# Attention paced more slowly beside the FFN, eight rooms for down outputs, x loads first, k spilled once

**Profile.** How to read it: one execution, slowest core, us unless ns; L and a number is a source line. 1 busy time by engine, 2 the same in 40 slices (tenths; PEclk the granted TensorE clock), 3 DMA queues, 4 the chain that set the end, 5 groups by cost and what they waited for, 6 DMA issues and landing times.

```text
span 3138.2 us, 40955 instructions; the slowest of 8 cores (3106.9 to 3138.2 us)
## 1 busy us (share of the span) xinstructions
PE 2984.8 (95%) x14499; PEld 1319.0 (42%) x14784; DVE 2698.6 (86%) x2594; ACT 2147.8 (68%) x2125; POOL 418.6 (13%) x620
## 2 busy tenths in 40 slices
PE   4899999999999999999999999999998999999999
PEld 2344444444444444444444444444443444444444
DVE  4788998999999999999999999999998898998101
ACT  3688888888888888888787878785554455445101
POOL 0011111010001010111010101011221222222111
PEclk9888999999999999999999999999999999999999
DMA  7667687455555555454444444458889889889864
GB/s 196 208 191 218 214 237 206 126 140 144 132 138 136 153 141 148 128 135 111 124 116 120 111 121 114 122 163 260 241 254 317 249 231 306 248 252 287 253 212 150
DMA packets 236632, 576.92 MB, mean 184 GB/s; under 512 B 18448, under 2 KB 125968, under 8 KB 215568
## 3 DMA queue, kind: packets, MB, share of 16 engines
q0 software_dynamic: 88416, 374.92, 44.9%
q1 hardware_dynamic: 147296, 199.26, 19.7%
q10 hardware_dynamic: 720, 0.10, 0.0%
HBM read 229.77 MB, written 90.18 MB: 102 GB/s over the span
## 4 chain that ended last, share of the span: by engine, by line
PE 44%; DVE 30%; issue 15%; DMA 7%; ACT 4%; SPq 1%; DVEq 0%; POOL 0%; ACTq 0%; POOLq 0%
PE pb L971 15%; PE pb L937 12%; PE pb L935 12%; DVE E_b L817 9%; DVE E_b L769 6%; DVE z L789 5%; DVE z L795 3%; DMA E_b<-E_b 2%; PE pb L1005 2%; DMA wring<-wgu_pk 1%; DVE gs L693 1%; DVE z L720 1%; ACT E_b L592 1%; DVE z L801 1%; DVE z L718 1%
## 5 line engine op out<-in xcount | busy, mean ns | idle before, releaser
L937 PE MATMUL pb<-xn,wring 128*128 128x512 bf16 x4095 | 1573.8, 384 | 13.9 <-DMA wring<-wgu_pk 1.6
L935 PE MATMUL pb<-xn,wring 128*128 128x512 bf16 x3902 | 1501.5, 385 | 9.9 <-DMA wring<-wgu_pk 6.8
L592 ACT ACTIVATE E_b<-E_b 128x4096 bf16<-128x4096 bf16 x256 | 925.0, 3613 | 181.8 <-DVE E_b L778 181.1
L935 PEld LDWEIGHTS pb<-xn,wring 128*128 128x128 bf16 x4096 | 404.6, 99 | 536.1 <-issue 132.1
L769 DVE TENSOR_TENSOR E_b<-qkv 128x4096 bf16<-128x4096 bf16 x256 | 584.9, 2285 | 22.0 <-PE pb L1005 21.8
L937 PEld LDWEIGHTS pb<-xn,wring 128*128 128x128 bf16 x4096 | 405.1, 99 | 444.2 <-issue 39.1
L778 DVE TENSOR_TENSOR E_b<-E_b,smax 128x4096 bf16<-128x4096 bf16 x256 | 585.0, 2285 | 0.1
L817 DVE TENSOR_TENSOR E_b<-E_b,u_b 128x4096 bf16<-128x4096 bf16 x256 | 585.0, 2285 | 0.1
L971 PE MATMUL pb<-xn,wring 128*128 128x512 bf16 x2269 | 513.0, 381 | 2.7
L1085 POOL DMA_DIRECT2D E_b<-E_b x256 | 225.5, 881 | 1485.2 <-DVE E_b L817 1379.0
L971 PE MATMUL pb<-xn,wqkv_b 128*128 128x512 bf16 x1738 | 397.0, 382 | 4.3 <-ACT us L555 2.1
(11 more groups left out here) (61 smaller groups left out, 1779.5 us busy)
## 6 DMA issues: line engine op xcount, KB each, us to landing
E_b<-E_b POOLq DMA_DIRECT2D x256, 512.0 KB, 5.3
wring<-wgu_pk POOLq DMA_DIRECT2D x100, 1024.0 KB, 6.2
wring<-wd_pk POOLq DMA_DIRECT2D x145, 512.0 KB, 5.3
wqkv_b<-wd_pk POOLq DMA_DIRECT2D x111, 512.0 KB, 5.9
fuse_d<-gs SPq DMA_DIRECT2D x128, 256.0 KB, 2.2
xn<-fuse_d SPq DMA_DIRECT2D x16, 2048.0 KB, 11.5
qkv<-qkv_d SPq DMA_DIRECT2D x30, 1024.0 KB, 6.4
fin<-x_fm SPq DMA_DIRECT2D x64, 256.0 KB, 5.1
```

Source lines behind the costliest of these rows:

```text
L592: e.activation(ev, ev, AF.Exp)._wait_ge(v_msub, t + 1).then_inc(a_exp, 1)
L935: e.matmul(pb[2 * (u % 2)][:, 0:TT], wring[:, w + c * 128:w + (c + 1) * 128], rv, start=(c == 0), stop=(c == CH - 1))
L937: o = e.matmul(pb[2 * (u % 2) + 1][:, 0:TT], wring[:, w + (CH + c) * 128:w + (CH + c + 1) * 128], rv, start=(c == 0), stop=(c == CH - 1))
```

**Old kernel.**

| what | us |
|---|---|
| median of 3 runs | 3133.47 (3123.85 to 3630.14) |
| profiled execution: its time | 3139.73 |
| its span, slowest core | 3138.2 (cores 3106.9 to 3138.2) |
| TensorE busy | 2984.8 (95%) |
| VectorE busy | 2698.6 (86%) |
| ScalarE busy | 2147.8 (68%) |
| granted TensorE clock, mean of cores | 0.981 to 0.993 |

**Computes.**

```python
xn = layernorm(x)                                  # [4, 4096, 2048]
# attention over the 32 channels of one token, feature by feature
qkv = einsum('nlck,cki->nlci', xn as [.., 32, 64], Wqkv) + bqkv
scores = einsum('nlcd,nled->nldce', q, k) / 8
ctx = einsum('nldcm,nlcd->nldm', softmax(scores), v)
s = ctx.transpose(0, 1, 3, 2) @ Wout + bout
# FFN with int8 weights and a scale per output
fuse = silu(xn @ w_gate * s_gate) * (xn @ w_up * s_up)   # 2048 -> 8192
g = silu(fuse @ w_down * s_down)                         # 8192 -> 2048
return x + s * g
```

**Modification.** Pace: `R1` and `R2` are raised, so the last group begins some 250 steps later; the exponential, sums, reciprocal, accumulation and projection are shifted by 2 or 4 steps, fuse math by 8. Start: the loads of the first weights follow x's second and third landing; the qkv matmuls of the first 512 tokens go at 1.25 a step; q, k and v are stored to DRAM once, and both halves of k are filled by two loads from it, for the first two slices too (k and v; q has a direct copy). End: down outputs alternate between `gs` and `us` (eight rooms), and the last 16 finals come after all attention, with x for them loaded into rooms of `E_b` that attention has left.

```diff
-R1 = 21.4
-R2 = 22.6
+R1 = 22.3
+R2 = 23.7
-D_EXP, D_SUM, D_RZ, D_ACC, D_PROJ = 10, 44, 46, 78, 100
+D_EXP = 12
+D_SUM = 48
+D_RZ = 50
+D_ACC = 80
+D_PROJ = 102
+F_LAG = 14
 def ln_step(ti):
-    return STEPS * NBH * (k // 4) + (24 if k < 4 else 12) + 36 * (k % 4)
+    return L_0 + L_D * k if k < 4 else STEPS * NBH * (k // 4) + 12 + 36 * (k % 4)   # 44, 29
+Q_STEP = [int(Q_0 + x / Q_RATE) for x in range(N_X)]      # 4, 1.25
...
+        def x_of(n):
+            return xfin[n % 4] if n < 48 else late_x[n // 4 - 12][:, n % 4 * 512:(n % 4 + 1) * 512]
+        def dn(n):
+            return (gs if n // 4 % 2 == 0 else us)[:, n % 4 * TT:(n % 4 + 1) * TT]
...
             def spill(f):
-                for own in (0, 1):
-                    for to in (0, 1):
-                        ... near copy to qkv, far store to qkv_d, both for each half
+                o = f % 12 * 256
+                e.dma_start(out=qkv_d[tt * 8:tt * 8 + 8, :, o:o + 256].rearrange("s p f -> p s f"),
+                            in_=stage[room].rearrange("p (s f) -> p s f", s=8)).then_inc(d_st[room], 16)
+                if 4 <= f < 8:
+                    ... copy of q to qkv
+            def load_k(s, signal):
+                for to in (0, 1):
+                    o = (s % 2) * 4096
+                    e.dma_start(out=qkv[64 * to:64 * to + 64, o:o + 2048].rearrange("p (w j) -> p w j", w=2),
+                                in_=qkv_d[s, :, 0:1024].rearrange("(w p) j -> p w j", w=2)).then_inc(signal, 16)
             def load_sub(s):
-                e.dma_start(out=qkv[:, (s % 2) * 4096:(s % 2 + 1) * 4096], in_=qkv_d[s]).then_inc(d_sub[s % 2], 16)
+                load_k(s, d_sub[s % 2])
+                e.dma_start(out=qkv[:, o + 2048:o + 4096], in_=qkv_d[s, :, 1024:3072]).then_inc(d_sub[s % 2], 16)
...
             def evict_down(n):
-                else:
-                    e.wait_ge(v_fin, 2 * (n - 4) + 2)
+                elif n >= 8:
+                    e.wait_ge(v_fin, 2 * (n - 8) + 2)
...
             # tensor_engine
-                    if S < N_X // 2:
-                        qkv_chunk(2 * S)
-                        qkv_chunk(2 * S + 1)
+                    for x in Q_T[S]:
+                        qkv_chunk(x)
...
         def gpsimd_engine(e):
-            e.dma_start(out=wring[:, 0:4096], in_=wgu_in[0]).then_inc(d_w[0], 16)
             e.memset(ident[:, :], 0.0).then_inc(g_ident, 1)
+            e.wait_ge(d_x[1], 16)
+            e.dma_start(out=wring[:, 0:4096], in_=wgu_in[0]).then_inc(d_w[0], 16)
+            e.wait_ge(d_x[2], 16)
             e.dma_start(out=wqkv_b[:, :], in_=wqkv_in).then_inc(d_wqkv, 16)
...
             # vector_engine: evictions of qkv spread around the first groups; in the loop over groups
-                while n_fin < 64 and ...:
+                while n_fin < 48 and ...:
                     final(n_fin)
```

More of the change, by code:

```diff
@@ L136, in n_zc @@
     return sum(z_way(v) == "M" and v % NZ == t % NZ for v in range(t + 1))
+L_0 = 44
+TR_0 = 32
+TR_D = 7
+L_D = 29
 def ln_step(ti):
     k = ti - 4
-    return STEPS * NBH * (k // 4) + (24 if k < 4 else 12) + 36 * (k % 4)
+    return L_0 + L_D * k if k < 4 else STEPS * NBH * (k // 4) + 12 + 36 * (k % 4)
 Q_SLOT = 36
@@ L169 @@
 LN_T = table(LAST, lambda ti: ln_step(ti) + 14, range(4, 16))
-TR_T = table(LAST, lambda v: ln_step(v // 4) + 32 + 7 * (v % 4), range(16, 64))
-TRE_T = table(LAST, lambda v: ln_step(v // 4) + 34 + 7 * (v % 4), range(16, 64))
+TR_T = table(LAST, lambda v: ln_step(v // 4) + TR_0 + TR_D * (v % 4), range(16, 64))
+TRE_T = table(LAST, lambda v: ln_step(v // 4) + TR_0 + 2 + TR_D * (v % 4), range(16, 64))
+Q_0 = 4
+Q_RATE = 1.25
+Q_STEP = [int(Q_0 + x / Q_RATE) for x in range(N_X)]
+Q_T = table(LAST, lambda x: Q_STEP[x], range(N_X))
+QE_T = table(LAST, lambda x: Q_STEP[x] + 1, range(0, N_X, 2))
 CH_T = table(LAST, chunk_step, range(N_X, 4 * N_X))
@@ L192, in build_program @@
     fuse_d = nc.dram_tensor("fuse_d", [NTT, 128, M * TT], BF16, kind="Internal").ap()
-    qkv_d = nc.dram_tensor("qkv_d", [NS, 128, 64 * 64], BF16, kind="Internal").ap()
+    qkv_d = nc.dram_tensor("qkv_d", [NS, 128, 48 * 64], BF16, kind="Internal").ap()
     s_d = nc.dram_tensor("s_d", [NS, 128, J * 64], BF16, kind="Internal").ap()
@@ L239, in build_program @@
         xfin = [fin[:, i * 512:(i + 1) * 512] for i in range(4)]
+        late_x = [e_f32[:, ROOM[NG - 6 + i] * 2048:(ROOM[NG - 6 + i] + 1) * 2048] for i in range(4)]
         sfin = [fin_bf[:, 4096 + i * 2048:4096 + (i + 1) * 2048] for i in range(2)]
@@ L246, in x_room, with dn4 @@
             return fin[:, 2048:4096] if ti % 2 == 0 else e_f32[:, 5 * 2048:6 * 2048]
+        def x_of(n):
+            return xfin[n % 4] if n < 48 else late_x[n // 4 - 12][:, n % 4 * 512:(n % 4 + 1) * 512]
+        def dn(n):
+            return (gs if n // 4 % 2 == 0 else us)[:, n % 4 * TT:(n % 4 + 1) * TT]
+        def dn4(gr):
+            return (gs if gr % 2 == 0 else us)[:, :]
         def wd_room(b):
@@ L258, in build_program @@
         d_fst = [sem(f"d_fst{i}") for i in range(2)]
-        d_near = sem("d_near")
+        d_v = sem("d_v")
         d_st = [sem(f"d_st{i}") for i in range(4)]
@@ L269, in build_program @@
         d_y = [sem(f"d_y{i}") for i in range(4)]
+        d_xl = [sem(f"d_xl{i}") for i in range(4)]
+        d_yl = sem("d_yl")
         g_ident = sem("g_ident")
@@ L308, in build_program, with st_count @@
         p_wd = sem("p_wd")
+        def st_count(room, f):
+            of = [v for v in range(f + 1) if (v % 4 if v < 12 else v % 2) == room]
+            return 16 * sum(2 if 4 <= v < 8 else 1 for v in of)
         def wait_tile(e, tt):
[L312 to L316, removed]
-            else:
-                e.wait_ge(d_st[0], 16 * (6 + 12 * tt))
-                e.wait_ge(d_st[1], 16 * (6 + 12 * tt))
-        def st_before(f):
[L323 to L328, removed]
+            for room in range(4 if tt == 0 else 2):
+                e.wait_ge(d_st[room], st_count(room, 12 * tt + 11))
+        def st_before(f):
+            return st_count(f % 4 if f < 12 else f % 2, f - 1)
         def sync_engine(e):
@@ L332, in load_x @@
                 if ti == 4:
[L333 to L336, removed]
+                    e.wait_ge(d_st[2], st_count(2, 11))
+                    e.wait_ge(d_st[3], st_count(3, 11))
                 if ti >= 6:
@@ L342, in spill @@
             def spill(f):
-                tt, g = f // 12, f % 12
+                tt = f // 12
                 room = f % 4 if tt == 0 else f % 2
-                st = stage[room]
-                s0 = 2 if tt == 0 else 0
                 if tt == 0:
@@ L351, in spill @@
                     e.wait_ge(a_p7, 48 + 4 * (f - 11))
[L352 to L360, removed]
@@ new lines, in spill @@
+                e.dma_start(out=qkv_d[tt * 8:tt * 8 + 8, :, o:o + 256].rearrange("s p f -> p s f"),
+                            in_=stage[room].rearrange("p (s f) -> p s f", s=8)).then_inc(d_st[room], 16)
+                if 4 <= f < 8:
+                    o = 2048 + (f - 4) * 256
+                    e.dma_start(out=qkv[:].rearrange("p (s f) -> p s f", s=2)[:, :, o:o + 256],
+                                in_=stage[room][:, 0:512].rearrange("p (s f) -> p s f", s=2)).then_inc(d_st[room], 16)
@@ new lines, in load_k, with load_k_first @@
+            def load_k(s, signal):
[3 more added lines that the diff above has]
+                                in_=qkv_d[s, :, 0:1024].rearrange("(w p) j -> p w j", w=2)).then_inc(signal, 16)
+            def load_k_first():
+                for i in range(4):
+                    e.wait_ge(d_st[i], 16)
+                load_k(0, d_sub[0])
+                load_k(1, d_sub[1])
@@ L374, in load_sub, with load_v_first @@
+            def load_v_first():
+                for i in range(4):
+                    e.wait_ge(d_st[i], 64)
+                e.dma_start(out=qkv[:].rearrange("p (s f) -> p s f", s=2)[:, :, 3072:4096],
+                            in_=qkv_d[0:2, :, 2048:3072].rearrange("s p f -> p s f")).then_inc(d_v, 16)
             def load_sub(s):
@@ L433, in load_xfin, with load_late_x @@
                             in_=x_fm[j * 128:(j + 1) * 128, tt * TT:(tt + 1) * TT]).then_inc(d_xfin[n % 4], 16)
+            def load_late_x(i):
+                e.wait_ge(p_ctx, N_PROJ[NG - 5 + i])
+                e.dma_start(out=late_x[i].rearrange("p (j n) -> p j n", j=4),
+                            in_=x_fm[i * 512:(i + 1) * 512, 3 * TT:4 * TT].rearrange("(j p) n -> p j n", p=128),
+                            ).then_inc(d_xl[i], 16)
             def store_y(n):
@@ L438, in store_y @@
                 e.dma_start(out=y_fm[j * 128:(j + 1) * 128, tt * TT:(tt + 1) * TT],
-                            in_=xfin[n % 4]).then_inc(d_y[n % 4], 16)
+                            in_=x_of(n)).then_inc(d_y[n % 4] if n < 48 else d_yl, 16)
             for ti in range(4):
@@ L444, in sync_engine @@
                 spill(f)
+                if f == 3:
```

(85 more changed lines are left out.)

**Estimate beforehand.** TensorE was taken to bound the kernel, with VectorE close behind and feeding it. The sum was 3133 - 38 (both waits) - 9 (x first) - 8 (qkv) + 3 (later weights) + 2 (end) = 3083 us, range 3050 to 3122.

**After the run.** Faster: a run takes 1.4% less time than it did.

The changed kernel takes 0.9855 of the time of before, interval [0.9806, 0.9903]: 3080.95 and 3088.19 us, against 3123.85 to 3133.47. Executions in which one die ran at a lower granted clock are left out of the ratios and of the times given here (with them the median of four is 3239.56). The profiled execution took 3088.19 us; its slowest core is core 1, where before it was core 6.

A forecast was written before the change was run, and what follows sets the result against it.

The forecast's parts named there:

- Waits for sums from 37 to about 7 us, 30 gained: TensorE's wait on VectorE for sums shrinks from 37.0 to about 7 us, by slower pace and sums 4 steps later.
- VectorE's load in mid-run down by 4%, to about 0.93: Mid-run: a group every 22.3 steps instead of 21.4 lowers VectorE's load from 0.965 to about 0.93.
- Wait for the accumulating transfer from 20.2 to about 12 us, 8 gained: TensorE's wait for the accumulating transfer falls from 20.2 to about 12 us, the transfer keeping its 22 steps.
- x asked for first, 9 us gained: Start: TensorE idles 32.0 us before its transposes, VectorE 18.6 for x; asking for x first brings about 9 us.
- the qkv matmuls' idle time, 8 gained: Start: qkv matmuls spread over more steps, without the spills' waits, lose about 8 of their 12.2 us idle time.
- later weights and k, 3 lost: Start: weights and the first k arrive later, which may give 3 us back.
- 0 to 2 us lost at the end: End: room for 250 more steps of attention, and eight rooms for down sums; 0 to 2 us lost.
- The rival: End: last attention lags, the final 16 outputs queue, TensorE waits for rooms, some 60 us, giving 3145; no own chance given.
- Granted clock: Whole run: a higher TensorE load may cost some of the granted clock; no size given, not in the sum.

**Why the forecast time was right, and which of its steps were not.**

The forecast was 3083 us from 3133; the kernel took 3081 to 3088, a ratio of 0.9855 [0.9806, 0.9903]. For each group of attention TensorE first reads what VectorE made (the sums), and later, after an accumulating transfer of 512 KB issued by GpSimd, projects the result. The main cause of the gain is the pace of these groups. Attention on VectorE was scheduled at one group in 21.4 steps of TensorE, which was more than VectorE could do: from 600 to 2070 us it was busy 1414 of 1470 us and waited 28 more for its own results (core 2), so TensorE, whose order is fixed, stood at the sums. At one group in 22.3 steps TensorE ran through (1465 of 1470 us busy, from 1446), and 192 gate units took 1477.7 us instead of 1509.8. Of these 32 us about 24 are idle time that went (28.0 to 4.3 us, medians of cores) and 8 are work put off to the down stage (busy 1481.2 to 1472.7); no work of TensorE went away. With the old pace alone put back the kernel took 3116.66 us, a ratio of 0.9955 to before: about 30 us of the 45 are the pace's.

That the time came so close is in part luck. Several steps missed, as told below, and they missed to either side. One thing outside the forecast's sum helped: up to the 64th gate unit TensorE was busy 529.3 us instead of 538.2, of which the one or two groups put off explain only a part; a granted clock that was higher there explains some of the rest, and how much isn't shown.

Step by step:

- *Waits for sums from 37 to about 7 us, 30 gained.* Right in size: 34.8 to 1.7 us, in the median of cores. Half of the reason given was wrong. The forecast also counted on the sums coming 4 steps later. With that alone undone the kernel took a ratio of 0.9860, the same; with the pace alone undone, the later sums cut their own wait to 14.8 us, but the wait for the transfer before the projection rose to 34.4 and the 192 gate units took 1508.5 us. Here the delay only moved the wait of an engine that was fed too slowly; less work per step removed it.
- *VectorE's load in mid-run down by 4%, to about 0.93.* It fell by less: to 0.953 on core 1, and by 1.9% on core 2 (1414.47 to 1387.66 us). The pace is set in steps of TensorE, and the steps went by 2% faster once it stopped waiting, so the groups per microsecond fell by 2% and not by 4. That was enough.
- *Wait for the accumulating transfer from 20.2 to about 12 us, 8 gained.* This step failed: 21.8 before and 21.5 after, in the median of cores. The forecast let the slower pace ease this wait by 8 us without a reason of its own. The wait came from the sixteen 2 MB loads of fuse, crowding a few transfers beyond the room of 22 steps that the schedule keeps between transfer and projection, and the change left both alone. With twelve of these loads left out 5.9 us of the waits were left, and the ratio was 0.9756 (15.4 us in the median of cores, some 30 on the slowest, where the rest isn't explained). In the traces 20.4 of the 22.2 us of this wait in the changed kernel, and 20.1 of 21.7 before (means of cores), were waits for a transfer that was in flight together with such a load. VectorE's lateness adds to it only where VectorE is behind: that was the case at the old pace with the later sums, 34.4 us. The Trainium skill, "DMA: Bandwidth & Descriptors", section "Issuing engines are not separate DMA queues", says that transfers issued by different engines share the same 16 DMA engines and interleave; the trace agrees: the crowded transfers are issued by GpSimd, the loads that crowd them by SyncE, and on core 1 the projections that waited 5.9 and 5.8 us came 18.4 and 11.5 us after a load's issue.
- *x asked for first, 9 us gained; the qkv matmuls' idle time, 8 gained; later weights and k, 3 lost: 14 in all.* The sum was near: with pace and delays put back, the new start, the single spill and the eight rooms left a ratio of 0.9967, about 10 us, and the last output came 12.2 us earlier than before. The first term alone is nearly all of that: with the first weights asked for at once again, the 4th gate unit came 10.4 us later and the last output 11.6; the ratio went from 0.9855 to 0.9880, which the intervals alone can't tell apart. The second term failed: the qkv matmuls' idle time went from 12.2 to 10.8 us only, on the slowest cores. The spread of these matmuls and the single spill weren't run apart, so how the rest divides stays open.
- *0 to 2 us lost at the end.* Too low on the cores that matter. Four cores wait 2.7 to 7.8 us in the last 150 us for an output room, and they are the four slowest (3067.7 to 3086.6 us, the others 3054.8 to 3058.3). From the 56th to the 64th output they take 115.5 to 122.9 us, the other four 112.7 to 113.4, all cores before 110.5; the rest of the spread between the cores arises earlier. With the old pace and delays put back it is 110.5 us too, so the eight rooms by themselves gave nothing there that can be seen. Behind the wait the granted clock is at the lower of its two levels (1.2 of 2.4 GHz) for a few us, which adds to it: on core 4 it was 0.55 from 3018 to 3022 us, in which 12 matmuls ran, and 1.00 in the next 4 us, in which 20 ran. Core 4, around 3000 us (PE, PEld, DVE, ACT, POOL busy, clock, DMA share, GB/s):

```profile
2985.00:3000.00 15.00, 15.00 (x71) 6.81 (x70) 0.00 (x0) 0.00 (x0) 2.55 (x5) 1.00 1.04 346
3000.00:3016.00 16.00, 9.07 (x43) 3.88 (x40) 1.26 (x3) 0.05 (x1) 1.67 (x4) 0.85 0.90 274
3016.00:3030.00 14.00, 13.10 (x51) 5.47 (x52) 11.25 (x22) 5.89 (x6) 1.06 (x2) 0.80 0.79 253
```

  Eight rooms don't run out by themselves; the finals that empty them start late. The rest of this point is argued from the trace, and no run removed it. On core 4 SyncE's queue asks for x of the last 16 outputs, four times 1 MB, and only then for the 0.5 MB of s that the first final needs. SyncE's queue on core 4, after (start, length, line):

```profile
2983.58 0.33 SPq L425 DMA_DIRECT2D s_d<-s_stage  x1
2983.99 3.10 SPq L461 DMA_DIRECT2D E_b<-x_fm  x4
2987.28 15.83 SPq L447 DMA_DIRECT2D fin<-s_d  x2
```

  and the chain of waits of core 4 there (start, length, what):

```profile
2987.28 27.33 DMA fin<-s_d
3015.17 0.70 DVE E_b L747
3015.95 0.70 ACT gs L614
3016.90 57.72 PE pb L1026 x256
```

  The s of the first final lands 27.33 us after it was asked for; the final, the eviction and TensorE follow at once. The Trainium skill, "DMA: Bandwidth & Descriptors", section "Queues, rings and completion order", has the descriptors of one issuing queue consumed in ring order on each DMA engine; the trace agrees, with the last of the x loads landing 24.1 us after its issue at 2985.86 us, and s 4.7 us behind it. Asking for s first is the next thing to try, and wasn't tried.
- *The rival: attention lags, 60 us lost at the end, 3145 us.* It didn't come. Its mechanism was there, at a tenth of the size: waits for rooms of up to 7.8 us.
- *Granted clock.* The fear that a busier TensorE is granted less didn't come true: 0.989 to 0.993 over the cores, against 0.981 to 0.993. Between 40 and 80 us the cores even got 0.87 to 0.91, where before they got 0.74 to 0.87.

**What to carry to other kernels.**

Where an engine's order of work is fixed beside a slower one's, set the pace by the slower engine's busy time plus its waits for itself; when that sum fills the window, a later read of its results only moves the wait, as a delay of 4 steps did here. Judge such a change at markers that both kernels pass, over all cores: a lead of 74 us in the middle was 56 at the end, since part of it was only work put off. Before crediting a wait on a DMA to the pace, look for a large load issued shortly before it, and order the loads by what is needed first, not by what can be asked for first: at the start that was worth 10 to 12 us here.

**What the runs showed of the hardware.**

An accumulating transfer of 512 KB within on-chip memory landed in 4.7 us at the median beside a DMA share of 0.49 (1000 to 2000 us), and in 7.0 beside 0.86 (2000 to 3050 us, core 1). Over all cores from 2000 us on it took 11.3 us at the median when in flight together with a 2 MB load from DRAM, and 6.4 otherwise; the late ones held TensorE up to 5.9 us on core 1, beyond the 22 steps kept for them. The last of four loads of x, 1 MB each, landed 16.4 us after its issue with the weights held back, and 28.3 us after it with the weights asked for beside them (core 2); TensorE's 4th gate unit came 10.4 us later by it. After a wait of TensorE of 7.8 us, up to 3016.9 us, the granted clock of core 4 was 0.55 from 3018 to 3022 us and 1.00 again from 3022; it had been 1.00 until 3008 us, while TensorE was busy without a pause.
